# The second batch norm's scale and shift on o in place, two chunks ahead, with x1 added by an identity matmul

**Trace summary.** One profiled execution on the slowest core, in us unless ns is written; L12 is line 12 of the kernel. 1 busy time (PEld: TensorE's weight loads), 2 busy tenths in 40 slices (PEclk: granted clock), 3 DMA queues, 4 the chain that ended last, 5 costly groups with the idle time before them and its releaser, 6 DMA issues.

```text
span 446.6 us, 6108 instructions
## 1 busy us (share of the span) xinstructions
PE 427.6 (96%) x2048; PEld 329.7 (74%) x2048; DVE 351.1 (79%) x789; ACT 308.7 (69%) x569; POOL 84.9 (19%) x159
## 2 busy tenths in 40 slices
PE   8899999997999999999999999999979999998994
PEld 7788888876878889999997888778746654444672
DVE  3369998898897779697877666999969995885885
ACT  3476667767768667675858555557789995881676
POOL 8000000000000000000000000228657730003783
PEclk9999999999999999999999999999999999999998
DMA  6411011200000000000000000011013200000355
GB/s 209 141 47 48 29 45 48 70 1 0 0 2 1 0 1 0 1 1 1 0 0 2 0 1 1 0 47 44 7 48 94 75 22 0 0 1 0 96 142 141
DMA packets 27144, 15.28 MB, mean 34 GB/s; under 512 B 1155, under 2 KB 26666, under 8 KB 27114
## 3 DMA queue, kind: packets, MB, share of 16 engines
q1 hardware_dynamic: 26306, 13.05, 10.1%
q0 software_dynamic: 736, 1.84, 1.2%
q10 hardware_dynamic: 72, 0.02, 0.0%
HBM read 10.70 MB, written 4.19 MB: 33 GB/s over the span
## 4 chain that ended last, share of the span: by engine, by line
PE 72%; ACT 13%; DVE 12%; issue 2%; POOL 0%; ACTq 0%; DVEq 0%; POOLq 0%
PE bank L578 8%; PE bank L580 8%; PE bank L579 8%; PE bank L901 6%; PE bank L590 5%; PE bank L592 5%; PE bank L591 5%; ACT hid L954 4%; PE bank L914 4%; ACT x L778 3%; PE bank L373 3%; PE bank L379 3%; PE bank L368 3%; PE bank L912 3%; PE bank L362 3%
## 5 line engine op out<-in xcount | busy, mean ns | idle before, releaser
L631 ACT ACTIVATE gate<-bank,gate_bias 128x512 f32<-128x512 f32 (+1 forms) x182 | 114.5, 668 | 50.5 <-PE bank L592 50.4
L822 POOL TENSOR_TENSOR h_sum<-H_hi,H_lo 128x512 f32<-128x512 f32 x16 | 21.5, 1348 | 280.3 <-DVE H_lo L693 273.0
L578 PE MATMUL bank<-H_hi,w_hi 128*128 128x512 f32 (+1 forms) x182 | 70.9, 390 | 2.9 <-ACT p_gate L420 1.3
L580 PE MATMUL bank<-H_hi,w_lo 128*128 128x512 f32 (+1 forms) x182 | 70.5, 387 | 0.0
L579 PE MATMUL bank<-H_lo,w_hi 128*128 128x512 f32 (+1 forms) x182 | 70.5, 387 | 0.0
L661 DVE TENSOR_TENSOR cell_in<-gate,gate 128x512 f32<-128x512 f32 (+1 forms) x32 | 21.5, 671 | 35.9 <-ACT gate L631 35.9
L590 PE MATMUL bank<-state_hi,w_hi 128*128 128x512 f32 (+1 forms) x128 | 49.0, 383 | 0.3 <-DVE state_lo L693 0.3
L592 PE MATMUL bank<-state_hi,w_lo 128*128 128x512 f32 (+1 forms) x128 | 48.8, 381 | 0.0
L591 PE MATMUL bank<-state_lo,w_hi 128*128 128x512 f32 (+1 forms) x128 | 48.7, 381 | 0.0
L637 ACT ACTIVATE cell_tanh<-cell 128x512 f32<-128x512 f32 (+1 forms) x50 | 30.5, 610 | 19.9 <-DVE cell L671 18.1
L578 PEld LDWEIGHTS bank<-H_hi,w_hi 128*128 128x128 f32 x182 | 34.2, 188 | 10.7 <-ACT p_gate L420 1.7
(11 more groups left out here) (142 smaller groups left out, 875.9 us busy)
## 6 DMA issues: line engine op xcount, KB each, us to landing
xs<-in_x_dram SPq DMA_DIRECT2D x16, 256.0 KB, 2.7
xr<-in_x_dram SPq DMA_DIRECT2D x16, 256.0 KB, 2.7
out_dram<-normed SPq DMA_DIRECT2D x16, 256.0 KB, 2.3
w_nat<-in_L_gnn_Wih_dram POOLq DMA_DIRECT2D x3, 256.0 KB, 5.1
w_nat<-in_L_gnn_Whh_dram POOLq DMA_DIRECT2D x3, 256.0 KB, 5.2
w_nat<-in_L_gnn_Wih_dram SPq DMA_DIRECT2D x1, 256.0 KB, 3.4
w_nat<-in_L_gnn_W_dram POOLq DMA_DIRECT2D x2, 128.0 KB, 3.1
wg<-in_L_gnn_Wg_dram SPq DMA_DIRECT2D x2, 64.0 KB
```

Of the source, the lines that this page charges most:

```text
L578: nc.tensor.matmul(ps, w_hi[p - 1][0][:, g, :], in_hi, start=True, stop=False)
L580: last = nc.tensor.matmul(ps, w_lo[p - 1][0][:, g, :], in_hi, start=False, stop=step == 0)
L631: nc.scalar.activation(gate[x][g][:, 0:n], gate_bank_of(x, g)[:, 0:n], FUNCS[g], bias=gate_bias[:, j:j + 1]).then_inc(gates_out[x], 1)
```

**Old kernel.**

- time, median of 3 runs: 447.95 us (447.81 to 449.2)
- time of the profiled execution: 448.55 us
- span of the profile: 446.6 us
- busy share: TensorE, VectorE, ScalarE, GpSimd: 96%, 79%, 69%, 19%
- third pass (first diagonal at 407.87 us to the end): 38.7 us
- in it: VectorE statistics of one batch, four in a row: 285 ns, 0.89 us
- VectorE reciprocal; aggregates of a chunk; one normalised batch: 0.16; 0.38; 0.38 us
- ScalarE root; three normalised batches in a row: 0.30; 1.16 us
- GpSimd negated mean; shift row: 0.22; 0.20 us
- granted TensorE clock from 404 to 440 us: 1.00 of full speed

**Task.**

```python
def batchnorm(x, gamma, beta):                 # over all 64*128 rows
    return (x - mean(x, 0)) * rsqrt(var(x, 0) + 1e-5) * gamma + beta

x1 = layernorm(x + gnn_lstm(x, adj, ...))      # first part; not touched here
agg = einsum('nm,bmd->bnd', A_hat, x1)         # x1: (64, 128, 128), float32
h   = relu(batchnorm(agg @ W1.T + b1, g1, be1))    # 256 features
o   = h @ W2.T + b2                                # 128 features
out = layernorm(x1 + batchnorm(o, g2, be2))        # over the last axis
```

**Patch.** The scale and the shift are applied to o where it lies in SBUF, by one instruction per chunk with a per-partition scale and shift: VectorE does chunks 0 and 1, GpSimd the others, two chunks ahead of its place in the loop. The diagonals, the ones matmul, the copy of the shift and GpSimd's sum into x1_plus are gone. x1 enters its bank first, by a matmul of the identity with x1 itself (start=True), up to four chunks ahead, and o follows by four matmuls with the identity as the moving operand. All eight banks form the ring. The filler matmuls ahead of the pass give place to the x1 matmuls of chunks 0 to 3. ScalarE normalises 3 batches of even chunks and all 4 of odd ones, where VectorE has none; in chunks 14 and 15 the two engines take 2 each. The hunks with tile and semaphore declarations alone are left out.

```diff
@@ -723,10 +718,24 @@
         TURN, LN, LN_END, AGG2, HIDDEN, STATS = 0, 1, 2, 3, 5, 7
         MIX, START, END_DVE, END_ACT = range(4)
         POOL1 = slice(3, NB)
-        BY_ACT, BY_DVE = range(0, 3), range(3, NB)
+        BY_ACT = range(0, 3)
+        SCALED_BY_DVE = 2
         hT_bank, agg2_bank, o_bank = bank[4:6], bank[6:8], bank[4:6]
         hid_bank = [bank[0:2], bank[2:4]]
-        mix_bank, shift_bank = bank[0:RING], bank[6]
+        AHEAD = 4
+        mix_bank = bank
+
+        def end_by_act(c):
+
+            return 2 if c >= CHUNKS - 2 else 3 + c % 2
+
+        def parts_by_dve(c):
+
+            return sum(end_by_act(n) < NB for n in range(c + 1))
+
+        def wait_ended(engine, c):
+            engine.wait_ge(part_a, CHUNKS + c + 1)
+            engine.wait_ge(part_b, CHUNKS + parts_by_dve(c))
 
         def columns(c):
             return slice(c * COLS, (c + 1) * COLS)
...
@@ -772,16 +781,20 @@
                 pool.wait_ge(rstd_out, n + 1 - EARLY)
             nc.gpsimd.tensor_tensor(shift_row[k][:, :, 0], neg_mean[k][:, :, 0], rstd[k][:, :, 0], ALU.mult).then_inc(shift_out, 1)
 
-        def ln_by_act(act, n, k, rows_of, target_of):
+        def scale_outputs(engine, c, counter):
+            here = o_all[:, columns(c)]
+            engine.tensor_scalar(here, here, scale[:, 2, :], shift[:, 2, :], ALU.mult, ALU.add).then_inc(counter, 1)
+
+        def ln_by_act(act, n, k, rows_of, target_of, batches):
             act.wait_ge(shift_out, n + 1)
-            for b in BY_ACT:
+            for b in batches:
                 last = nc.scalar.activation(target_of(b), rows_of(b), ACT.Identity, bias=shift_row[k][:, b, :],
                                             scale=rstd[k][:, b, :])
             last.then_inc(part_a, 1)
 
-        def mix_rows(ring):
-
-            return lambda b: mix_bank[ring][:, b * D:(b + 1) * D]
+        def mix_rows(c):
+
+            return lambda b: mix_bank[c % len(bank)][:, b * D:(b + 1) * D]
 
         def batch_norm(dve, count, which, gain, bias, done):
 
...
@@ -803,15 +816,13 @@
                 need(sp, res_out, c - SLOTS + 1)
                 sp.dma_start(xr[c % SLOTS][:, :, :], x_v[:, batches_of(c), :]).then_inc(xr_in[c % SLOTS], 16)
             for c in range(CHUNKS):
-                sp.wait_ge(part_a, CHUNKS + c + 1)
-                sp.wait_ge(part_b, CHUNKS + c + 1)
+                wait_ended(sp, c)
                 sp.dma_start(out_v[:, batches_of(c), :], normed[c % RING][:, :, :]).then_inc(stored[c % RING], 16)
             for k in range(RING):
                 sp.wait_ge(stored[k], 16 * (CHUNKS // RING))
 
         def pool_gnn2(pool):
             nc.gpsimd.memset(eps[:, :], EPS).then_inc(eps_made, 1)
-            nc.gpsimd.memset(ones2[:, :], 1.0).then_inc(ones2_made, 1)
             nc.gpsimd.memset(minus_half[:, :], -0.5).then_inc(half_made, 1)
             pool.wait_ge(half_made, 1)
 
...
@@ -833,11 +844,8 @@
                 nc.gpsimd.tensor_tensor(mine, mine, rstd[k][:, POOL1, :].to_broadcast(shape), ALU.mult).then_inc(part_b, 1)
 
             def third_pass(j):
-                c = at_chunk(j, MIX)
-                if c is not None:
-                    need(pool, mix_made, c + 1 - SLOTS)
-                    nc.gpsimd.tensor_tensor(x1_plus[c % SLOTS][:, :, :], x1[:, batches_of(c), :],
-                                            shift_all[:, :, :].to_broadcast([128, NB, D]), ALU.add).then_inc(plus_out, 1)
+                if j + SCALED_BY_DVE < CHUNKS:
+                    scale_outputs(nc.gpsimd, j + SCALED_BY_DVE, scaled_by_pool)
                 c = at_chunk(j, END_DVE)
                 if c is not None:
                     ln_shift(pool, CHUNKS + c, c % RING)
...
@@ -854,10 +862,7 @@
                 if j < CHUNKS:
                     sum_of_halves(j)
                 normalise(j - LN_END)
-            pool.wait_ge(hT_made, CHUNKS)
-            pool.wait_ge(part_a, CHUNKS)
-            pool.wait_ge(part_b, CHUNKS)
-            pool.wait_ge(shift_all_out, 1)
+            pool.wait_ge(bn2_done, 1)
             for j in range(CHUNKS + END_DVE):
                 third_pass(j)
 
...
@@ -901,18 +906,20 @@
                     last = nc.tensor.matmul(o_bank[k][:, :], w2T[:, h, :], hh[k][:, h, :], start=h == 0, stop=h == HALVES - 1)
                 last.then_inc(o_made, 1)
 
+            def kept_rows(c):
+                nc.tensor.matmul(mix_bank[c % len(bank)][:, :], ident[:, :], x1[:, batches_of(c), :].rearrange("p b d -> p (b d)"),
+                                 start=True, stop=False)
+
             def third_pass(c):
 
-                ring = c % RING
-                if c >= RING:
-                    pe.wait_ge(part_a, CHUNKS + c + 1 - RING)
-                    pe.wait_ge(part_b, CHUNKS + c + 1 - RING)
+                if c < SCALED_BY_DVE:
+                    pe.wait_ge(scaled_by_dve, c + 1)
+                else:
+                    pe.wait_ge(scaled_by_pool, c + 1 - SCALED_BY_DVE)
                 for b in range(NB):
-
-                    nc.tensor.matmul(mix_rows(ring)(b), o_all[:, c * COLS + b * T:c * COLS + (b + 1) * T], diag_scale[:, :], start=b == 0, stop=False)
-                pe.wait_ge(plus_out, c + 1)
-                nc.tensor.matmul(mix_bank[ring][:, :], ident[:, :], x1_plus[c % SLOTS][:, :, :].rearrange("p b d -> p (b d)"),
-                                 start=False, stop=True).then_inc(mix_made, 1)
+                    last = nc.tensor.matmul(mix_rows(c)(b), o_all[:, c * COLS + b * T:c * COLS + (b + 1) * T], ident[:, :],
+                                            start=False, stop=b == NB - 1)
+                last.then_inc(mix_made, 1)
 
             pe.wait_ge(gates_out[0], GATES_BEFORE[-1])
             for c in range(EARLY - AGG2):
...
@@ -922,16 +929,18 @@
             pe_busy(agg2_bank[0], 6)
             for c in range(CHUNKS):
                 second_pass(c)
-            pe_busy(agg2_bank[1], 4)
-            pe.wait_ge(ones2_made, 1)
-            pe.wait_ge(diags_made, 1)
-            nc.tensor.matmul(shift_bank[:, 0:D], ones2[:, :], diag_shift[:, :], start=True, stop=True).then_inc(shift_all_made, 1)
+            for c in range(AHEAD):
+                kept_rows(c)
             for c in range(CHUNKS):
                 third_pass(c)
+                if c + AHEAD < CHUNKS:
+                    if c + AHEAD >= len(bank):
+                        wait_ended(pe, c + AHEAD - len(bank))
+                    kept_rows(c + AHEAD)
 
         def act_ln_end(act, c):
             k = c % RING
-            ln_by_act(act, c, k, lambda b: res[k][:, b, :], lambda b: x1[:, c * NB + b, :])
+            ln_by_act(act, c, k, lambda b: res[k][:, b, :], lambda b: x1[:, c * NB + b, :], BY_ACT)
 
         def act_aggregated(act, c):
             k = c % SLOTS
...
@@ -975,8 +984,11 @@
                 c = at_chunk(j, END_ACT)
                 if c is not None:
                     ring = c % RING
-                    act.wait_ge(part_b, CHUNKS + c + 1)
-                    ln_by_act(act, CHUNKS + c, ring, mix_rows(ring), lambda b: normed[ring][:, b, :])
+                    if end_by_act(c) < NB:
+                        act.wait_ge(part_b, CHUNKS + parts_by_dve(c))
+                    else:
+                        need(act, stored[ring], 16 * (c // RING))
+                    ln_by_act(act, CHUNKS + c, ring, mix_rows(c), lambda b: normed[ring][:, b, :], range(end_by_act(c)))
                 c = at_chunk(j, START)
                 if c is not None:
                     ln_root(act, CHUNKS + c, c % RING)
...
@@ -990,8 +1002,6 @@
                 second_pass(c)
             act.wait_ge(bn_step, 5)
             nc.scalar.activation(broot[:, 2:3, 0], bmv[:, 2:3, 1], ACT.Sqrt, bias=eps[:, 0:1]).then_inc(bn_root, 1)
-            act.wait_ge(shift_all_made, 1)
-            nc.scalar.copy(shift_all[:, 0, :], shift_bank[:, 0:D]).then_inc(shift_all_out, 1)
             for j in range(CHUNKS + END_ACT):
                 third_pass(j)
 
...
@@ -1045,17 +1055,17 @@
                 if start is not None:
                     k = start % RING
                     dve.wait_ge(mix_made, start + 1)
-                    ln_stats(st[k], mix_rows(k))
+                    ln_stats(st[k], mix_rows(start))
                 if end is not None:
                     ln_rstd(dve, CHUNKS + end, end % RING)
                 if start is not None:
                     ln_aggr(dve, CHUNKS + start, start % RING)
-                if end is not None:
+                if end is not None and end_by_act(end) < NB:
                     e = end % RING
                     need(dve, stored[e], 16 * (end // RING))
                     dve.wait_ge(rstd_out, CHUNKS + end + 1 - EARLY)
-                    for b in BY_DVE:
-                        last = nc.vector.tensor_scalar(normed[e][:, b, :], mix_rows(e)(b), mean[e][:, b, 0:1], rstd[e][:, b, 0:1],
+                    for b in range(end_by_act(end), NB):
```

(16 more changed lines are left out.)

**Outcome.** Change in run time: -1.1%.

The kernel after the change took 443.48 us (median of 4 runs, 443.01 to 443.91); the kernel before 447.88 us (4 runs), which is 4.4 us apart. The ratio on record is 0.9888, with a 95% interval of 0.9875 to 0.9902: about 5 us less. The profiled execution after took 443.91 us, its span is 442.0 us, the one before 448.55 and 446.6.

The account below looks back on a forecast made before the run. The prediction took the third pass as bound by waits through TensorE, 1.87 us per chunk with GpSimd's wait; 2.3 + 1.3 + 0.8 + 0.4 = 4.8 us off 447.95 gave 443.1 us, with 441.5 to 445.0 holding it 8 times in 10.

Parts of the forecast that it names:

- The start: Start of the third pass: VectorE scales chunk 0 at once, four o matmuls follow, first statistics at about 409.6: 2.3 us saved.
- The middle: Third pass, 12 chunks: GpSimd's wait leaves TensorE, so a chunk takes 1.76 us, which saves 1.3 us.
- Chunks 12 to 15: After chunk 11: TensorE runs ahead, VectorE and ScalarE (mean 1.64 us) set the pace, against 1.87: 0.8 us more saved.
- The end: ScalarE's last rows: two fewer save 0.7 us, its fuller queue takes some back: 0.4 us saved.
- The way to the other side: Third pass: GpSimd's scale takes over 1.8 us, TensorE waits every chunk, about 450 us; chance 0.02 of slower by over 0.3%.

**Why the prediction was right: the total by its first half, the end by two errors that partly cancel.**

The predicted time was 443.1 us, 4.8 us less; the measured one was 443.48, which is 4.4 us less by the two medians and 5.0 by the ratio. The profiles are cut here at the starts of VectorE's layer norm statistics: the start of the pass runs from the last step of the batch norm to chunk 0, the middle from chunk 0 to 12, then come chunks 12 to 15, and the end. The main cause of the measured gain is that the shift of the second batch norm no longer has a way of its own through TensorE, ScalarE and GpSimd: with that shift simply left out of the kernel before, the pass became 3.31 of the 5.20 us shorter, and the kernel took 445.08 us against 448.55. The rest is x1 standing in its bank before o comes (0.66 us at the start), and TensorE running ahead over the last chunks (3.91 us from chunk 12 to 15, against 5.26 with the shift left out).

**The start, 2.3 us predicted, 2.24 measured.** Right: the first statistics came 4.23 us after the start of the shift before, 1.99 now. 1.58 us of it is the shift's chain (a diagonal, a matmul with ones, a copy, GpSimd's sum of 1.27 us), by the kernel without the shift. The other 0.66 is the x1 matmul that is done before the scale is known, less what scaling 512 columns costs over 128. Against the kernel without the shift, the time from the first o matmul to the statistics went from 2.02 to 1.20 us, and that matmul started 0.16 us later, behind an instruction of VectorE of 0.55 us in place of 0.29.

**The middle, 12 chunks at 1.76 instead of 1.87 us, 1.3 us predicted, 1.27 measured.** Right: 22.29 us became 21.02. The prediction took the wait for GpSimd off TensorE's path since its instruction would cost no more than the old sum and runs two chunks ahead. The lead is enough, and so is a shorter instruction. In the kernel before, with the sum still at 1270 ns and one chunk more of lead, twelve chunks took 21.02 us; after, with the scale at 767 ns and no lead, 20.95. (The shorter instruction was only tried in the kernel after, where x1 is in its bank already.) What had cost 1.87 us was a loop over two chunks: statistics, reciprocal, GpSimd's shift row, the sum behind it in the same queue, the identity matmul, statistics again, 3.76 us where TensorE needs 3.50 for its matmuls of two chunks. It was not GpSimd's load, though there was not much room: GpSimd was busy for 18.23 of the 22.29 us before, and with one chunk more of lead for 19.39 of 21.02. Four banks or eight make no difference here, as 21.02 us was reached with either; whether the last chunks need eight was not tried.

**Chunks 12 to 15, 0.8 us predicted, 1.83 measured.** The step that was off. The prediction let ScalarE, at a mean of 1.64 us per chunk, set the pace of the statistics once TensorE runs ahead; against 1.87 that is 0.7 us for these three intervals and 0.9 for four, and it took 0.8. VectorE sets it, since it waits only for a root and not for ScalarE's rows: the three intervals took 3.91 us, 1.22, 1.49 and 1.20, close to the 1.6 and 1.2 us that the prediction itself gave VectorE for an even and an odd chunk. ScalarE does fall behind, but its backlog shows in the next stretch. The x1 lead, GpSimd's lead and the new sharing are all needed for this: with x1 one chunk ahead instead of four the stretch took 5.25 us, with GpSimd scaling each chunk in its own step 4.87, and with ScalarE taking three batches and VectorE one of every chunk, as before, 4.53.

**The end, 0.4 us saved predicted, 0.14 lost measured.** From the last statistics to the end it took 6.67 us before and 6.81 after. The prediction had ScalarE's two rows fewer save 0.7 us and its fuller queue take 0.3 back. Two things eat the gain. ScalarE comes with a backlog of 0.44 us more: its last root started 1.77 us after the last statistics (436.96 - 435.19), and 1.33 before (441.26 - 439.93). And 2 and 2 do not run side by side: VectorE's two batches of chunk 15 took 0.73 us and ScalarE's two 0.81, one after the other, with ScalarE waiting 0.38 us. So from ScalarE's last root to its last row it took 2.23 us instead of 2.50, 0.27 less where 0.7 was expected. It is the program that orders them so, by a semaphore; both read one PSUM bank. The Trainium skill has a reason for such an order (PSUM — Partial Sum Buffer, section PSUM bank collisions raise a hardware error): two engines may not access one bank in the same quadrant at once, reads against reads included. The trace shows only the wait for the semaphore, and no run here shows the rule: an execution without that order was not tried. Still the 2 and 2 are worth having: with chunks 14 and 15 shared like the others the end took 7.38 us.

Together the last two stretches were put at 1.2 us and came to 1.69, and the pass at 4.8 against 5.20: the first was 1.0 us too small, the second 0.5 too large, and that they cancel in part was luck. The time came out 0.4 us above the prediction all the same. The part ahead of the pass took 0.60 us longer in the profile after than in the one before, and in the eight profiles of the study it took anything from 407.18 to 408.27 us; what makes this spread is not shown. That the total hit within 0.4 us is therefore no proof of its terms, which only the stretches give.

**The way to the other side**, GpSimd's scale at over 1.8 us, which would have made the kernel slower, did not come: it took 0.77 us, against 1.27 for the sum of two tensors. The Trainium skill (GPSIMD Engine Reference, section Engine selection) has GpSimd about twice slower than VectorE for operations with two inputs, and roughly at line rate for those with one. For two inputs the trace agrees: GpSimd's sum took 1270 ns, and VectorE's operation on two tensors of that size in SBUF (p_cell) 682 ns, a factor of 1.86. For one input no run has VectorE scaling without GpSimd beside it.

**What to carry to other kernels.**

When an engine waits in every second step for another that still has idle time, follow the wait back until it returns to itself: a loop over two steps is broken by one more buffer of lead or a shorter instruction, and more of either buys nothing there. Work that does not need a late result (here x1) goes into the bank before it, and the lead pays twice, at the start of the stage and over its last steps. For those last steps count each engine's pace without the one that set it before, and do not count two engines as parallel where the program lets them read one bank only in turn.

**What the runs showed of the hardware that was not expected.**

GpSimd's scaling of o in SBUF takes longer while VectorE scales o too, and VectorE's seems to. The instructions of the scaling line in the kernel after, and in the kernel where GpSimd scales all chunks (duration ns as min/median/max, first and last start in us):

```profile
L786 POOL TENSOR_SCALAR hid<-hid,scale,shift x14: 762/768/1028, 408.5 to 430.8; 128x512 f32<-128x512 f32 x14
L786 DVE TENSOR_SCALAR hid<-hid,scale,shift x2: 545/732/920, 408.5 to 408.9; 128x512 f32<-128x512 f32 x2
```

```profile
L786 POOL TENSOR_SCALAR hid<-hid,scale,shift x16: 765/767/769, 408.3 to 434.2; 128x512 f32<-128x512 f32 x16
```

Where VectorE scales nothing, GpSimd takes 765 to 769 ns every time. Beside VectorE's two its first took 1028 ns and its second, from 409.56 us on, 0.92 us; and of VectorE's two equal instructions the first took 545 and the second 920. The other three kernels in which both scale show the same within 8 ns (1030 to 1034; 546 or 547 and 922 to 926). VectorE scaling with GpSimd idle was not run, so its part is argued from the 545. The Trainium skill has this as contention (GPSIMD Engine Reference, section Key points): the two share their SBUF interfaces and contend when VectorE works in a mode that uses two ports, or reads two inputs from SBUF. No run shows the mode itself; the 545 ns fit it, as VectorE's 128x512 instruction of the same kind that reads PSUM took 751 ns in this kernel. Chunk 1 is scaled by 409.85 us all the same, and TensorE comes to it at 410.92; whether the 545 ns of chunk 0, which is on the path, contain some of it was not tried.
